# Moving the short piece of TensorE's step behind the eight matmuls with w2

## What was changed

Within a step, `f2` is issued ahead of `misc`. Nothing else is touched.

```diff
                 u = k - 16 - LC
                 if 0 <= u < 16 * NG:
                     cv(u // 16, u % 16)
-                misc(p, m)
                 u = k - 32 - LF
                 if 0 <= u < 16 * NG:
                     f2(u // 16, u % 16)
+                misc(p, m)
```

## The computation

```
xn = layernorm(x)
q, k, v = xn @ (basis @ coeffs.T)            # basis 1024x128, three sets of coeffs
scores  = (q @ k.T) * decay**(max(diff - 1, 0)) * (diff > 0)
s       = (scores @ v) @ o_w.T * out_scale
h = bit_linear(xn, w1)                       # int8 rows, ternary weights
h = silu(depthwise_conv1d(h, conv_w, conv_b))    # 3 taps along the sequence
g = silu(bit_linear(h, w2))
x = x + s * g
```

## The kernel as it stood

| | |
|---|---|
| time, median of 3 runs | 1359.48 us (1358.91 to 1359.69) |
| the profiled execution's own time | 1363.18 us |
| its span on the slowest core, core 1 | 1361.6 us |
| spans of the eight cores | 1348.9 to 1361.6 us |
| mean granted TensorE clock, by core | 0.971 to 0.976 |
| TensorE busy | 1185.6 us, 87% of the span |
| VectorE, ScalarE, GpSimd busy | 892.5, 650.6, 154.9 us |

### Profiler output for the unedited kernel

How to read it: one execution, slowest core, us unless ns; L and a number is a source line. 1 busy time by engine, 2 the same in 40 slices (tenths; PEclk the granted TensorE clock), 3 DMA queues, 4 the chain that set the end, 5 groups by cost and what they waited for, 6 DMA issues and landing times.

```text
span 1361.6 us, 24884 instructions; the slowest of 8 cores (1348.9 to 1361.6 us)
## 1 busy us (share of the span) xinstructions
PE 1185.6 (87%) x8666; PEld 836.8 (61%) x8666; DVE 892.5 (66%) x1302; ACT 650.6 (48%) x1089; POOL 154.9 (11%) x381
## 2 busy tenths in 40 slices
PE   0135467679999999999999999999999999999997
PEld 0023255457777777777777777777777777777542
DVE  3789956785666657575767575757575665636564
ACT  1234558845454545454544545454545454433530
POOL 0103710020101010101000010101010100000000
PEclk9998689979999999999999999999999999999999
DMA  8847477620121211112111212020211111111212
GB/s 241 264 145 203 162 226 236 216 82 32 32 63 32 63 32 35 60 32 63 32 63 32 63 32 63 22 63 13 63 32 63 33 32 32 32 32 32 63 32 77
DMA packets 24601, 106.33 MB, mean 78 GB/s; under 512 B 2976, under 2 KB 5664, under 8 KB 18080
## 3 DMA queue, kind: packets, MB, share of 16 engines
q1 hardware_dynamic: 24480, 104.74, 25.3%
HBM read 87.95 MB, written 16.78 MB: 77 GB/s over the span
## 4 chain that ended last, share of the span: by engine, by line
PE 77%; DVE 9%; DMA 4%; issue 4%; ACT 3%; SPq 1%; DVEq 0%; POOL 0%; ACTq 0%; POOLq 0%
PE psB L322 16%; PE psE L355 15%; PE psF L355 15%; PE psA L322 14%; PE psC L341 6%; PE psD L341 6%; DVE sb_raw L521 3%; DMA sb_raw<-w1r 2%; DMA sb_raw<-w2r 2%; DVE sb_sums L593 1%; DVE sb_qs L687 1%; PE psG L404 1%; PE psG L307 1%; ACT sb_raw L810 1%; PE psH L307 1%
## 5 line engine op out<-in xcount | busy, mean ns | idle before, releaser
L355 PE MATMUL psE<-sb_w2q,sb_h 128*128 128x512 fp8e4 x1024 | 388.0, 379 | 7.5 <-ACT sb_g L900 3.9
L355 PE MATMUL psF<-sb_w2q,sb_h 128*128 128x512 fp8e4 x1024 | 388.0, 379 | 0.0
L322 PE MATMUL psB<-sb_xqT,sb_w1q 128*128 128x256 bf16 x2048 | 259.1, 282 | 44.6 <-DVE sb_w1q L519 33.4
L322 PE MATMUL psA<-sb_xqT,sb_w1q 128*128 128x256 bf16 x2048 | 252.0, 278 | 19.3 <-DVE sb_w1q L521 11.7
L322 PEld LDWEIGHTS psB<-sb_xqT,sb_w1q 128*128 128x128 fp8e4 x2048 | 206.2, 101 | 100.9 <-issue 48.4
L322 PEld LDWEIGHTS psA<-sb_xqT,sb_w1q 128*128 128x128 fp8e4 x2048 | 203.1, 100 | 71.9 <-issue 22.3
L864 ACT ACTIVATE sb_h<-psD,sb_convb 128x256 f16<-128x256 f32 x256 | 107.6, 473 | 230.9 <-PE psD L341 230.9
L864 ACT ACTIVATE sb_h<-psC,sb_convb 128x256 f16<-128x256 f32 x256 | 107.4, 473 | 219.2 <-PE psC L341 219.2
L687 DVE TENSOR_TENSOR sb_qs<-sb_h,sb_rb 128x1024 f32<-128x1024 f16 x128 | 156.4, 1222 | 44.0 <-ACT sb_rb L810 35.2
L640 DVE TENSOR_TENSOR sb_h<-psB,sb_scolb 128x512 f16<-128x512 f32 x128 | 88.5, 691 | 136.6 <-PE psB L322 136.6
L355 PEld LDWEIGHTS psE<-sb_w2q,sb_h 128*128 128x128 f16 x1024 | 100.3, 98 | 109.9 <-issue 13.6
(11 more groups left out here) (132 smaller groups left out, 1120.1 us busy)
## 6 DMA issues: line engine op xcount, KB each, us to landing
sb_raw<-w2r SPq DMA_DIRECT2D x32, 1024.0 KB, 5.8
sb_raw<-w1r SPq DMA_DIRECT2D x18, 1024.0 KB, 17.9
sb_xin<-x SPq DMA_DIRECT2D x16, 1024.0 KB, 6.0
sb_xres<-x SPq DMA_DIRECT2D x32, 512.0 KB, 5.3
out<-sb_g SPq DMA_DIRECT2D x32, 512.0 KB, 3.9
sb_basis_f<-basis SPq DMA_DIRECT2D x1, 512.0 KB, 7.7
sb_basisT_f<-basisT SPq DMA_DIRECT2D x1, 512.0 KB, 7.8
sb_coef_f<-qc SPq DMA_DIRECT2D x1, 128.0 KB, 3.5
```

The costliest lines, as they stand in the source:

```text
L322: mm = t.matmul(out=psAB[m % 2][:, cc * 256:(cc + 1) * 256], lhsT=w1q[:, 2 * m + cc, dk, :], rhs=xqT[p % 2][:, dk, :], start=(dk == 0), st ...
L355: mm = t.matmul(out=bank[:, 0:512], lhsT=ring[i % 3][:, c, 1 + tl * 128: 129 + tl * 128], rhs=w2q[:, c, o:o + 512], start=(c == 0), stop=( ...
```

## Expected

The prediction took TensorE to bound the kernel, with almost no gaps. Its terms gave a loss of 4 to 7 us less 0.7, trimmed to about 4 us: 1363.4 us, range 1359.3 to 1367.5.

## Timing with the edit

The edit cost 0.55% of the run time.

The kernel now takes 1367.22 us (median of 4 runs, 1366.47 to 1367.29) against 1359.59 us for the kernel before (median of 4 runs): a ratio of 1.0055, 95% interval 1.0038 to 1.0073, or 5 to 10 us more. The profiled execution is one of these runs: its own time is 1366.47 us, its span on the slowest core, now core 4, 1364.9 us. TensorE's busy time is the same (1185.6 us before, 1185.7 after), so the loss is waiting. Spans also scatter by several microseconds before the middle begins, while weights are still loaded (on the cores of the trace before, phase 3 begins between 322 and 335 us), so the stages are compared one by one.

A forecast was written before the change was run, and what follows sets the result against it.

The forecast's parts named there:

- can win only 0.7 us: TensorE from 400 us on: no matmul is removed, so only the short piece's 0.7 us wait for the maxima can go.
- step 8: Middle tiles: the final product 1.72 us later delays VectorE's rounding; step 9's w2 matmuls wait 0.1 to 0.4 us, 1.3 to 5 us in all.
- the drain: End of the kernel, less work to hide behind: later maxima and row scale cost 1.5 to 2 us, plus about 1 us.
- the late row maxima and the row scale: Drain: transposed maxima about 1.0 us later, row scale behind them; the last tile's first w2 matmuls wait 1.5 to 2 us.
- about 1 us where the w1 matmuls have just ended: Drain, where w1's matmuls have just ended: a wait on VectorE of about 1 us.
- keep some room: Gates at steps 0 and 8: they lose the short piece's 0.43 us as cover but keep some room; no cost was added.
- for slack: Final sum: 4 to 7 us less 0.7, trimmed for slack to about 4 us.

## Looking back

### Why the direction was right and the forecast loss half of the measured one

The forecast was a loss of about 4 us, to 1363.4 us, with a range of 1359.3 to 1367.5. The kernel became 7.6 us or 0.55% slower (1359.6 to 1367.2 us; 0.38 to 0.73%), which is about twice that and 0.3 us below the upper end of the range. The main cause is one of the short pieces: the product for the final output, in steps 0 and 8 of each phase. With that piece alone behind the w2 matmuls the kernel was 0.61% slower (0.45 to 0.78%). With that piece alone kept ahead of them, and all the others behind, it took the time of before (0.01% more, interval -0.09 to 0.10%).

- The forecast said that the change can win only 0.7 us, because TensorE waits nowhere else for a short piece after 400 us. This held: that wait vanished, and no other gain above 0.04 us per phase appeared. In the middle the trace before shows TensorE busy for all 850.00 us from 400 to 1250 us, and after each group of convolution matmuls the next piece starts within 0.67 us, so moving the other pieces only changed the order of equal work.
- The forecast named step 8: VectorE has the final product in its list ahead of an eviction and the rounding, so a product that comes 1.72 us later delays the rounded rows that step 9's w2 matmuls need, so that these wait 0.1 to 0.4 us in some 13 tiles. The traces show 0.29 us, in 13 phases; net of 0.04 us won back at step 3 that is 3.2 us. This part was right in mechanism and size. The full size takes both moves: with the final output's product alone late a phase was 71.54 us, half the loss, since step 9's own short piece of 0.17 us again ran inside the wait. The chain was shown to be one of order: with VectorE's list changed so that the rounding stands ahead of the final products, and the product still late, a phase fell from 71.67 to 71.38 us. The Trainium skill, page "TensorE: Matmul & The Clock Gate", section "Architectural detail: the array is 16× 32×32, not 1× 128×128", calls ScalarE's and VectorE's queues strictly first in, first out; the trace agrees, with a rounding whose input was ready at 727.10 us and that began at 731.07, behind a product for which VectorE sat idle 2.16 us.
- The step that failed is the drain (from the last w1 matmul to the last w2 matmul). The forecast gave it 1.5 to 2 us at the last tile's first w2 matmuls, from the late row maxima and the row scale that VectorE makes of them, plus about 1 us where the w1 matmuls have just ended; the drain grew by 5.1 us (97.8 to 102.9). The late maxima and row scale are the small part: with every piece late but the final product's, new waits of 1.0 us stood at the last tile's first w2 matmuls, the 0.7 us wait for the maxima was gone, and the drain grew by only 0.6 us. The forecast placed the step 8 chain in the middle alone. In phases 16 and 17 there are no w1 matmuls to fill the time between the late product and step 9, and the same chain made waits of 1.27 and 1.93 us there. That these lie near the forecast's 1 and 1.5 to 2 us is luck: the places were named, but for another cause.
- The forecast said of the w2 matmuls' waits for ScalarE's gates that the 0.43 us of cover lost at steps 0 and 8 would cost nothing, since the gates "keep some room". This failed in the drain, too. In the middle it held: no wait for a gate appeared. In the drain TensorE already waited for the gates five times before the change, 3.9 us in all, a row that the forecast itself names; where it waits already there is no room. The product's 0.43 us had cost nothing while it ran inside those waits. Moved behind the w2 matmuls it cost its full length each time: 5 x 0.43 = 2.2 us, and the waits went from 3.9 to 6.1 us. With the product late at step 0 alone the waits and the drain grew by 1.3 us, which is three of the five.
- The forecast added its terms up to 4 to 7 us less 0.7 and then trimmed them to about 4 "for slack". The terms as written (1.3 to 5, 1.5 to 2, about 1) add to 3.8 to 8 us, or 3.1 to 7.3 less the 0.7. It names no row for the trim, and the measured sum is 8.3 us by stages (3.2 in the middle, 5.1 in the drain), 7.6 us by the medians.

A side lesson on reading: the 0.29 us wait in the middle is in no row of the list of waits. The group ahead of it, six matmuls of the convolution, starts at 730.96 us with 0.82 us shown, so only 0.13 us before the next start at 731.91 looks idle. The Trainium skill, page "Perfetto Trace Analysis", section "Tensor Engine Instruction (MATMUL, LD_WEIGHTS)", says that the profiler estimates the end of a matmul; the trace agrees in that the same six matmuls one step earlier show 0.82 us too, while the next piece starts 0.66 us after them (726.40 to 727.06). Distances between starts found the wait.

### What to carry to other kernels

When a piece moves behind other work on a full engine, follow each result to the engine that consumes it, and see what stands behind the consumer in that engine's list: on VectorE here, an instruction that waited held up a rounding whose rows had been ready for 4.0 us. Do the sum for each stage anew, the drain above all, where the filler is gone; the product that ran inside an existing wait was free here, and moving it behind that wait cost its whole length, 0.43 us, each time. Compare small changes by the distance of starts of the same instruction in consecutive rounds, which here differs by 0.02 us at most between the cores of a run in the middle, when the whole time of the kernel before scatters by nearly 4 us (1357.07 to 1360.87 in 19 runs).

### What was not expected of the hardware

The pair of float32 matmuls with ones at step 3 of a phase and the eight matmuls behind it took 1.34 to 1.35 us where they follow the convolution (three kernels, 11 of the 12 phases; 1.31 in the last) and 1.30 to 1.31 us where they follow the w2 matmuls (the other three kernels). With all short pieces but the final product moved, a phase was 71.38 instead of 71.42 us. The neighbour alone does not make the 0.04 us: the like pair at step 6 took 0.43 us behind either. The rows of weight loads give a hint. Before the change the first load of step 3's pair starts only 0.07 us ahead of its matmul (707.90 and 707.97), that of step 6's, behind the convolution too, 0.11 us (721.93 and 722.04), and after the change that of step 3's 0.21 us (705.62 and 705.84). Whether the late load makes the 0.04 us was not tried.
